# A transformer block with top-2 experts: a new order of the prologue and new places for the side work in the batch loop

## The diff under test

The prologue does the interpolation matrix's cast on ScalarE, splits `rel` into high and low so that each bias product is one pass of split operands, uses six banks for them (`st` and `sm`), does six products before the projections and ten after, and gives the projections two banks. The fill of 32 rows of `ks` becomes a small DMA of ones, V's weights and the second batch are loaded later, the list weights earlier, and query scores wait for one half of the heads at a time. In the loop the side work gets new places: the x transposes for two batches ahead at the end of the second step, both V projections in the second step into `v_next` (copied to `vaug` at the next batch's start), the two leading query scores before the last values product, row statistics earlier, the rank work after the maxima. Stores and loads of the split rows wait for q and k apart.

```diff
-STEP_GEN = (6, 4)
+FIRST_RELS = 6
+V_AFTER = (3, 7)
+STEP_GEN = (3, 7)
...
-QK_AT = ((7, 9), (5, 8))
+QK_AT = ((5, 7), (4, 7))
...
-VALUES_LEFT_AT = 0
+V_AT = (9, 11)
-X_AT = (2, 3)
+FIRST_X_AT = (1, 2)
+X_AT = (14, 16)
...
-MEANS_AT = 7
-ROWS_OUT_AT = (8, 10)
-ROW_STATS_AT = (9, 11)
-ROW_MEANS_AT = 12
-GUESS_AT = 13
+MEANS_AT = 5
+ROWS_OUT_AT = (6, 8)
+ROW_STATS_AT = (7, 9)
+ROW_MEANS_AT = 10
+GUESS_AT = 11
...
+        rel_s = probs[0:2 * S, 0, 0, :].rearrange("p (h a j) -> p h a j", h=H, a=1)
+        rel_parts = [t[0:2 * S, :, :].rearrange("p c d -> p (c d)").rearrange("p (h a j) -> p h a j", h=HH, a=2)
+                     for t in (wv_hi, wv_lo)]
...
 # SyncE
             sp.wait_ge(mt_ready, 1)
-            sp.dma_start(ks[0:2 * S, :, :, :].bitcast(F32).rearrange("p a h n -> p (a h) n"),
-                         mt_r[:, :, :].bitcast(F32).to_broadcast([2 * S, H, N])).then_inc(ks_rel, 16)
+            load_rel(0)
+            for dst, src in ((wv_s[:, :, :], w["wv"].rearrange("(k p) o -> p k o", p=P)), (bv_s[:, :], w["bv"]),
+                             (xt[:, :, :], x[1].rearrange("(t p) d -> p t d", p=P))):
+                sp.dma_start(dst, src).then_inc(wv_in, 16)
+            sp.wait_ge(consts, CONSTS)
+            sp.dma_start(ks[MAX_ROW:MAX_ROW + 1, :, :, :].bitcast(F32).rearrange("p a h (t n) -> p (a h t) n", n=P),
+                         ones_row).then_inc(ks_one, 16)
+            load_rel(1)
...
 # GpSimd
-            nc.gpsimd.memset(ks[3 * S:P, :, :, :].bitcast(F32), 1.0).then_inc(consts, 1)
+            nc.gpsimd.memset(ones_row, 1.0).then_inc(consts, 1)
...
 # ScalarE
+            act.wait_ge(mt_in, 64)
+            nc.scalar.copy(mt_r[:, 0, :], mtf[:, :]).then_inc(mt_ready, 1)
+            for half in range(2):
+                nc.scalar.copy(rel_parts[half], rel_s[:, half * HH:(half + 1) * HH, :, :].to_broadcast([2 * S, HH, 2, S])
+                               ).then_inc(rel_high_ready, 1)
+            for h in range(FIRST_RELS):
+                rel_high(h)
...
+            def v_moved(b):
+
+                act.wait_ge(gen_free, v_gen(b - 1) + 2).then_inc(act_wait_apart, 1)
+                nc.scalar.copy(vaug[:, :, :, :, 0:DH].rearrange("p a t h d -> p (a t h) d"),
+                               v_next[:, :, :, :, :].rearrange("p a t h d -> p (a t h) d")).then_inc(v_ready, 1)
...
 # VectorE
-            dve.wait_ge(mt_in, 64)
-            nc.vector.tensor_copy(mt_r[:, 0, :], mtf[:, :]).then_inc(mt_ready, 1)
             dve.wait_ge(x0_in, 16)
-            for t in range(NT):
+            for t in range(2):
+                statistics(t, xh)
+            rel_rest(0)
+            for t in range(2, NT):
                 statistics(t, xh)
             deviations(0)
-            for h in range(H):
...
+            rel_rest(1)
+            for h in range(2):
+                rel_low(h)
+            weights_low(0, wqk_lo[:, 0], wqk_hi[:, 0], wq_s)
+            weights_low(1, wqk_lo[:, 1], wqk_hi[:, 1], wk_s)
+            for h in range(2, FIRST_RELS):
+                rel_low(h)
+            for c in range(DC):
+                low_part(0, 0, c, gen_bank(c))
...
+            for h in range(FIRST_RELS, HH):
+                rel_low(h)
+            dve.wait_ge(wv_in, 16 * MORE_WEIGHTS)
             for t in range(NT):
                 statistics(t, xt)
+            for h in range(HH, H):
+                rel_low(h)
+            weights_low(2, wv_lo, wv_hi, wv_s)
             dve.wait_ge(xh_ready, NT)
             deviations(1)
...
 # TensorE, prologue
-            for h in range(H):
-                if h >= ST_BANKS:
-                    pe.wait_ge(r_low, h - ST_BANKS + 1)
-                nc.tensor.matmul(st[h % ST_BANKS][0:2 * S, :], relr[:, h, :, :].rearrange("p a j -> p (a j)"),
-                                 mtf[0:S, :], start=True, stop=True).then_inc(r_ready, 1)
+            def rel_product(h):
+                pe.wait_ge(rel_ready, h // HH + 1)
+                if h >= FIRST_RELS:
+                    pe.wait_ge(r_low, h + 2 - FIRST_RELS)
+                nc.tensor.matmul(rel_bank(h)[0:2 * S, :],
+                                 rel_parts[h // HH][:, h % HH, :, :].rearrange("p a j -> p (a j)"), mt_r[:, 0, :],
+                                 start=True, stop=True).then_inc(r_ready, 1)
...
-                    project(0, half, a, 2 + 2 * half + a)
+                    g = 2 + 2 * half + a
+                    project(0, half, a, g, gen_bank(g))
+            for h in range(FIRST_RELS, HH):
+                rel_product(h)
+            pe.wait_ge(wv_in, 16 * MORE_WEIGHTS)
+            bias_products(2, wv_s).then_inc(bias_in, 1)
+            for h in range(HH, H):
+                rel_product(h)
...
-            pe.wait_ge(ks_rel, 16)
+            pe.wait_ge(ks_rel[0], 16)
             pe.wait_ge(r_low, H)
-            for h in range(2):
-                pe.wait_ge(rows_in[0][h], 64)
             for n in range(UJOBS):
+                if n % (UJOBS // 2) == 0:
+                    pe.wait_ge(rows_in[0][2 * n // UJOBS], 64)
                 query_scores(0, 0, n)
+                if n in V_AFTER:
+                    j = V_AFTER.index(n)
+                    project_v(j, 6 + j, gen_bank(6 + j))
...
 # TensorE, end of a step
                 if ahead:
-                    transpose_max(un + 1, max_gen(g, half, more))
+                    transpose_max(un + 1, max_gen(b, half, more, more_x))
+                if more:
+                    leading(b, half)
                 values(un, half, 1, po_at(b, post, f"v{half}1"))
-                if half and more:
-                    project_v(0, g + 3)
```

More of the change, by code:

```diff
@@ L94 @@
 BEFORE_AT = 10
[L95 to L102, removed]
+SLOTS_AT = 12
+RANKS_AT = 13
+TOTALS_AT = 14
+SHARES_AT = 15
+MASKS_AT = 16
 def earlier_use(n, banks):
@@ L311, in attention @@
         split_step, split_ready = sem("split_step"), sem("split_ready")
-        scr_out = [sem(f"scr_out{i}") for i in range(2)]
+        scr_out = [[sem(f"scr_out{i}{j}") for j in range(2)] for i in range(2)]
         rows_in = [[sem(f"rows_in{i}{j}") for j in range(2)] for i in range(2)]
+        v_ready = sem("v_ready")
         st_ready, st_free = sem("st_ready"), sem("st_free")
@@ L343, in guessed_at, with rel_bank, gen_bank, step_gen @@
             return 2 * LN_STEPS + LN_MORE * (b + 1)
[L345 to L349, removed]
+        rel_banks = st + sm
+        def rel_bank(h):
+            return rel_banks[h] if h < FIRST_RELS else rel_banks[1 + (h - FIRST_RELS) % (FIRST_RELS - 1)]
+        def gen_bank(g):
+            return pg if g % 2 == 0 else st[0]
+        def step_gen(b, half):
+            first = isinstance(b, int) and b == 0 and half == 0
+            last = isinstance(b, int) and b == B - 1
+            return FIRST_GEN + GEN * b + half * STEP_GEN[0] + (0 if first or last else DC)
+        def qk_gen(b, half):
+            first = isinstance(b, int) and b == 0 and half == 0
+            return step_gen(b, half) + (DC if first else 0)
+        def v_gen(b):
+            return step_gen(b, 1) + 2
+        def x_gen(b):
+            return step_gen(b, 1) + 4 if not isinstance(b, int) or b >= 0 else FIRST_GEN
+        def max_gen(b, half, more, more_x):
+            if not more:
+                return step_gen(b, half)
+            if half and more_x:
+                return x_gen(b) + 2
+            return v_gen(b) + 2 if half else qk_gen(b, 0) + 2
         @block.sync
         def _(sp):
-            sp.sem_inc(scr_out[1], 32)
+            for a in range(2):
+                sp.sem_inc(scr_out[1][a], 16)
             sp.sem_inc(x1_out, 32)
@@ L377, in load_x, with store_split, stored, load_rows @@
                              ).then_inc(x_in, 16)
[L379 to L387, removed]
+            def store_split(b, half, a):
+                sp.wait_ge(split_ready, 2 * (2 * b + half) + a + 1)
+                sp.dma_start(scratch_qk[half, a].rearrange("t p n -> p t n"), qsp[:, a, :, :].bitcast(F32)
+                             ).then_inc(scr_out[half][a], 16)
+            def stored(b, half, a):
+                sp.wait_ge(scr_out[half][a], 16 * (b + 1 + half)).then_inc(sp_wait_apart, 1)
+            def load_rows(b, half, part, sides):
                 heads = slice(HH // 2 * part, HH // 2 * (part + 1))
@@ L413, in store_x1, with step @@
                                  ).then_inc(x1_out, 16)
-            def step(b, half, post, more, one_more):
+            def step(b, half, post, more, one_more, more_x=True):
                 un = 2 * b + half
-                g = FIRST_GEN + GEN * b + half * STEP_GEN[0]
                 if half and post:
@@ L422, in step @@
                 if more:
[L423 to L427, removed]
+                    store_split(b + 1, half, 0)
+                    sp.wait_ge(st_ready, UJOBS * un + UJOBS // 2).then_inc(sp_wait_apart, 1)
+                    stored(b + 1, half, 0)
+                    load_rows(b + 1, half, 0, (0,))
```

(191 more changed lines are left out.)

193 lines of the change are left out of this document (93 added, 100 removed).

## The computation

```python
# x: (8, 512, 256); 16 heads of 16; 8 experts, top 2, hidden 1024
def attn(x):
    xn = layernorm(x) * gamma + beta
    q, k, v = heads(xn @ Wq.T + bq), heads(xn @ Wk.T + bk), heads(xn @ Wv.T + bv)
    rel = einsum('ni,hij,mj->hnm', M, rel_bias, M)   # M: (512, 32) interpolation; last row and column 0
    a = where(causal, q @ k.T / 4 + rel, -inf)
    return merge(softmax(a) @ v) @ Wo.T + bo
def ffn(x):
    gate = x @ W_gate
    mask = softmax(where(gate >= second_largest(gate), gate, -inf))
    return mean_over_experts((relu(x @ W1 + b1) @ W2 + b2) * mask)
x = layernorm(x + attn(x))
return layernorm(x + ffn(x))
```

## The kernel as it stood

| | |
|---|---|
| median of three runs | 1156.45 us (1152.86 to 1161.38) |
| profiled execution | 1158.89 us, span 1157.0 us |
| TensorE busy | 966.6 us (84%) |
| VectorE, ScalarE, GpSimd busy | 598.3, 570.6, 480.6 us |
| TensorE busy, 20 to 40 us | 20.0 of 20 us |
| TensorE busy, 60 to 80 us | 9.7 of 20 us |
| TensorE busy, 250 to 330 us (loop) | 73.55 of 80 us |
| TensorE busy, 700 to 1100 us (experts) | 387.3 of 400 us |

### One profiled run, no edit

How to read it: one execution, slowest core, us unless ns; L and a number is a source line. 1 busy time by engine, 2 the same in 40 slices (tenths; PEclk the granted TensorE clock), 3 DMA queues, 4 the chain that set the end, 5 groups by cost and what they waited for, 6 DMA issues and landing times. The chain is left out here.

```text
span 1157.0 us, 23579 instructions
## 1 busy us (share of the span) xinstructions
PE 966.6 (84%) x7465; PEld 801.6 (69%) x7465; DVE 598.3 (52%) x1500; ACT 570.6 (49%) x1127; POOL 480.6 (42%) x688
## 2 busy tenths in 40 slices
PE   6857899998999998989840799999989999999930
PEld 1435676666666676667520699999989999999930
DVE  5545566657666776656432344444544354544324
ACT  2303556455555555464610555565655565655515
POOL 5141415343425253422133645445445544544523
PEclk9988999999999999999975799999999999999975
DMA  6082536374553536254511622433424242232246
GB/s 145 18 173 88 129 74 166 74 164 92 121 134 91 144 77 153 61 142 81 180 42 47 164 37 49 115 73 82 112 46 109 46 81 37 47 46 38 50 89 224
DMA packets 73205, 111.01 MB, mean 96 GB/s; under 512 B 10688, under 2 KB 56128, under 8 KB 69952
## 3 DMA queue, kind: packets, MB, share of 16 engines
q1 hardware_dynamic: 51696, 85.39, 29.3%
q0 software_dynamic: 17296, 20.79, 11.1%
q10 hardware_dynamic: 4160, 4.19, 1.1%
HBM read 67.29 MB, written 40.70 MB: 93 GB/s over the span
## 5 line engine op out<-in xcount | busy, mean ns | idle before, releaser
L842 DVE TENSOR_REDUCE mx<-sm 128x1 f32<-128x512 f32 (+2 forms) x384 | 180.2, 505 | 122.6 <-PE sm L1205 121.8
L689 ACT ACTIVATE probs<-st 128x512 f32<-128x512 f32 x320 | 187.4, 598 | 104.1 <-PE st L1218 92.1
L1659 ACT ACTIVATE hT<-ph,b_s 128x256 f32<-128x256 f32 x296 | 124.7, 475 | 132.3 <-PE ph L1594 130.7
L1608 PE MATMUL py<-w_hi,hT_hi 128*128 128x256 f32 x592 | 171.4, 289 | 14.9 <-issue 11.8
L1727 DVE TENSOR_TENSOR hT_lo<-hT,hT_hi 128x512 fp32r<-128x512 f32 x148 | 102.1, 690 | 149.3 <-ACT hT_hi L1662 149.2
L1594 PE MATMUL ph<-xT_hi,w_hi 128*128 128x256 f32 x592 | 169.5, 286 | 2.6 <-DVE xT_lo L1706 2.6
L1594 PE MATMUL ph<-xT_lo,w_hi 128*128 128x256 f32 x592 | 169.1, 286 | 0.0
L1594 PE MATMUL ph<-xT_hi,w_lo 128*128 128x256 f32 x592 | 168.9, 285 | 0.0
L1608 PE MATMUL py<-w_hi,hT_lo 128*128 128x256 f32 x592 | 168.4, 285 | 0.0
L1608 PE MATMUL py<-w_lo,hT_hi 128*128 128x256 f32 x592 | 168.3, 284 | 0.0
L1205 PE MATMUL sm<-ks,qs 112*128 112x512 f32 (+3 forms) x512 | 155.1, 370 | 0.0
(11 more groups left out here) (203 smaller groups left out, 1804.2 us busy)
## 6 DMA issues: line engine op xcount, KB each, us to landing
scratch_qk<-early SPq DMA_DIRECT2D x32, 512.0 KB, 2.8
early<-in_w SPq DMA_DIRECT2D x16, 1024.0 KB, 5.2
qs<-scratch_qk SPq DMA_DIRECT2D x32, 256.0 KB, 3.9
ks<-scratch_qk SPq DMA_DIRECT2D x32, 256.0 KB, 5.8
early<-in_x SPq DMA_DIRECT2D x8, 512.0 KB, 5.9
qs<-scratch_qk SPq DMA_DIRECT2D x32, 128.0 KB, 4.6
ks<-scratch_qk SPq DMA_DIRECT2D x32, 128.0 KB, 5.2
xb<-in_x SPq DMA_DIRECT2D x8, 512.0 KB, 7.0
```

The source lines that it names most:

```text
L689: nc.scalar.activation(probs[:, q, JOBS * (pair % 2) + j, :], st[n % ST_BANKS][:, :], ACT.Exp).then_inc(st_free, 1)
L842: ins = nc.vector.tensor_reduce(mx[:, 2 * pair + a, t:t + 1], bank[:, at:at + cols], AX.X, ALU.max)
L1608: ins = nc.tensor.matmul(py[h][:, 0:D], lhs[:, f, cols], rhs[e % 2][:, f, :], start=(f == 0 and n == 0), stop=(f == FC - 1 and n == 2))
L1659: nc.scalar.activation(hT[:, f, :], ph[i][:, f % 2, :], ACT.Relu, bias=b1_s[:, e, f:f + 1], scale=1.0).then_inc(h_ready, 1)
```

## Measured

The kernel now needs 3.6% less time.

| | before | after |
|---|---|---|
| median (four runs each) | 1154.65 us | 1113.17 us (1112.48 to 1118.18) |
| ratio after to before, 95% interval | | 0.964, [0.959, 0.9691] |
| profiled execution, span | 1158.89, 1157.0 us | 1112.48, 1110.7 us |
| first projection starts | 49.47 us | 21.14 us |
| first maxima on VectorE | 74.47 us | 42.64 us |

A forecast was written before the change was run, and what follows sets the result against it. The prediction took a serial chain to bound the prologue and a nearly always busy TensorE the loop, where only waits can be saved: 1156 - 34 (prologue) - 13 (loop) = 1109 us, range 1092 to 1130.

The forecast's parts named there:

- 34 from the prologue: Prologue up to the first key score: it comes near 63 us instead of 97.14, 34 us saved, less if DMA lands late.
- 13 from the loop: Batch loop: removing most of TensorE's waits, about 2 us in each of seven passes, counted as 13 us saved.
- putting only six relative-bias products ahead: Prologue: six products in one pass, fill dropped, cast on ScalarE; projections start near 20 us, 29 earlier.
- a cast of 5.90 us beside the fill: Prologue: VectorE's matrix cast delays the first statistics; with it moved, they can follow the input by about 6 us.
- the first maxima at 46 us: Prologue: first maxima put at 46 us, after projections near 20 us.
- ten more products and the next batch's statistics: Prologue, before the first maxima: bias products draining through VectorE and next batch's deviations work against waiting for half the heads' rows.
- The wait for list constants and weights: Prologue, between first score and first key score: this wait for list constants and late weights goes, some 6 us.
- the waits for x1 (13.3 us), exponentials (8.1) and the tie count (4.8): Loop: TensorE's waits, mostly removed by leading query scores, earlier row statistics and a later tie count.
- a cover that grows shorter: Loop: shorter cover of the maxima's DMA, with v's copy on ScalarE, gives some back; no separate size.

## Looking back

### Why the prediction was right, and where its account was not

**The main cause is the prologue, shown.** Of the 46.3 us between the profiled spans (1157.0 and 1110.7), 36.1 lie before the first key score, with which the batch loop starts: 97.14 us before and 61.07 after. With the loop put back to its old form and the new prologue kept, the kernel took 1123.29 us, ratio to before 0.9703, against 0.964 with both; the first key score came at 61.54 us, and the span was 37.4 us below that of before. The forecast was 1109 us, with 34 from the prologue and 13 from the loop, against 1113.17 measured.

**What in the prologue: the products' passes more than their place.** The prediction said that putting only six relative-bias products ahead would let the projections begin near 20 us, 29 earlier; they began at 21.14, 28.3 earlier. The time was right, the reason only in part. With all 16 products put ahead again, still in one pass, the projections came 6.0 us later but the first key score only 2.2: the products' other half is VectorE's work, and VectorE was ready for the first maxima at 42.7 us in either order; only the rows of k, stored behind the projections, then came later. With the order kept and the products in plain float32 again, the first key score came 10.7 us later: ten products of up to 1.71 us each then last to 47.2 us, in part since the granted clock fell to 0.50 under them, and the scores need all of them. With both put back it came 17.7 us later. So one pass over split operands is the largest single part found, and its worth lies in the work after the projections, which the prediction named but did not price by itself.

**The cast and the fill.** The prediction had the first statistics stand behind a cast of 5.90 us beside the fill, and took both away. With both put back into the new prologue, statistics began at 11.89 us instead of 4.74 and the first key score came 5.1 us later: right. But with the 16 slow products also put back, the same two cost 0.5 us: the products in six banks held TensorE to 34.8 us with them and to 33.6 without. Their price depends on what else holds the chain.

**The rest of the prologue, half of its gain, was not isolated.** Products, order, fill and cast put back together leave the first key score at 79.23 us, 17.9 before that of the old kernel. By the landmarks, 7.9 of it are at the start of the projections: TensorE's idle time behind the first products is 0.85 us with six banks and was 5.49 with three, and V's bias columns (24 columns in 5.28 us against 16 in 3.57) came later. Another 7.3 lie between first projection and first maxima (17.7 against 25.0), where scores wait for half the heads' rows and q and k go apart, and 5.4 between the transpose of the first maxima and the first key score (4.35 against 9.71), where the late list weights stood; 2.6 are lost again as V's projections moved in between. These were read from traces and not tried one by one.

**The prologue's sum came out by two misses.** The prediction put the first maxima at 46 us and the first key score 17 us behind them, at 63. Measured were 42.64 and 18.4 behind. It had thought that ten more products and the next batch's statistics would take back all that waiting for half the rows gives; they did not (21.5 us from first projection to first maxima, against 25.0 in before). The wait for list constants and weights did go (9.71 us fell to 2.93 between transpose and first key score), but V's projections, which in before ran while the first rows were still on their way, now stand among the first scores and cost 2.5 (12.96 us grew to 15.50 between first maxima and transpose). This is read from the landmarks.

**The loop: the term that was too large.** The prediction took away most of the waits for x1 (13.3 us), exponentials (8.1) and the tie count (4.8), and counted 13 us. The tie count's wait went and the exponentials' fell to 0.9, with another 1.4 at a key score. But x1's stayed at 11.4: of it 5.9 stand in the last batch behind the loop, out of reach of the new places, and the seven in the loop fell only from about 1.05 to 0.75 us each. And a new wait of 10.7 us came, for k's rows: the leading query scores moved ahead of the last values product, while the change also put k's store into the queue behind the wait for q's store. The loop gave 7.4 us up to the last transpose of maxima. When the two stores were issued together the wait for k's rows fell to 0.8, the loop gained 9.9 us more (453.7 to 443.8), and the kernel took 1107.25 us, ratio 0.9556. The prediction had named a cover that grows shorter, but for the wrong DMA, that of the maxima.

**The range** of 1092 to 1130 us held. That the gain of 46.3 us between the profiles lies so near the 47 forecast is in part luck: a prologue 2.1 us better than counted and 2.8 us of scatter behind the loop stood against a loop 5.6 us short. By the medians the kernel gained 41.5.

### What to carry to other kernels

Price a changed prologue at the last thing that its first real step needs, not at the first: here a delay of 6.0 us at the projections reached the first key score as 2.2, and slow products behind the projections, which moved those by 2.3 us, moved the key score by 10.7. When an engine's waits are shortened by moving its work forward, look at what the moved work itself reads, and at whether its producer waits in a queue behind somebody else's landing; here, issuing both stores before waiting for either gave 9.9 us. Two causes removed together need runs with each alone and with both: here two that cost 2.2 and 10.7 alone cost 17.7 together, and a third that cost 5.1 alone cost 0.5 on top of them.

### What the runs showed of the hardware

The cast of 64 x 512 elements took 0.62 us on ScalarE, and 5.90, 5.98 and 5.78 us on VectorE in the three kernels where GpSimd filled 32 rows of `ks` meanwhile; each time it ended 0.28 us after the fill. No run has this cast on VectorE without the fill, so that the fill holds it up is read from the common ends. The Trainium skill, "SBUF — State Buffer", section "Who interferes with whom", says that VectorE's two-port modes, which a cast can enter, and GpSimd exclude each other for a whole instruction; the common ends agree, while no run here shows which mode the cast was in.

At the same pace of the clock a float32 product of 512 columns took 1.71 us and one over split operands 0.43 (starting at 8.33 us, three in 1.51 us, the last of them counted to its end), a ratio of 4.0. The Trainium skill, "FP8 and Floating Point Precision", section "TensorE Precision Notes", gives true float32 four passes through the array; the times agree, though the trace lists two records a product.

The granted clock of after reads 1.00 in every stretch of 2 us from 20 to 30 us, yet the projections' matmuls of 512 columns started 0.43 us apart up to 26.40 us and 0.23 apart behind it, TensorE being busy without a break from 21.14 us on. 0.43 us is the pace of the lower of the two levels (512 / 0.43 is 1.2 columns a ns). So the column can show full speed where the matmuls run at half: records of plain float32 products came 0.85 us apart in before at 1.00 (20 to 40 us), and 0.85 apart again at 0.50 (37 to 47 us) in the kernel that has the plain products back. What sets the pace while the column reads 1.00 no run here shows.
